# A four-layer block in one kernel: norms ordered ahead, zeros set later, half-size expert tiles, and a first head group stored ahead of the rest

## What was changed

Nine things are edited. (1) The constants are loaded from two issuing queues, and the rest of x after the late weights. (2) ScalarE runs one small Exp ahead of its work. (3) In the lead the first 32 of 128 partitions of the split Q and K are stored first, with a semaphore of their own; K and Q of group 0 wait only for those. (4) In the last attention passes some side jobs stand in other slots. (5) The zeros and marks of the units are set by GpSimd from slot 18 of the last pass on. (6) The first product of h (`hx`) is issued apart, before the second. (7) `h`, `hT` and the norm `ln2` of unit n+1 come before the position work of unit n-1 and the last jobs of unit n; the ScalarE half of the norm (`ln2a`) stays at the head of unit n+1. (8) The tiles that all have their rows at the end are cut: 25 tiles of 256 rows, then 21 of 128. (9) The transposes of the last attention outputs (`oT3`) go behind the first gate product.

```diff
-LATE_OUT = {"oT1": (22,), "oT2": (26,)}
+LATE_PASS = {"i": (19, 20, 21, 23), "g": (26, 28, 29, 30), "oT1": (22,), "oT2": (25,)}
+LATE_TANH = (19, 24, 31)
+ZEROS_AT = 18
-EARLY = (27, 28)
+EARLY = (26, 27)
...
-NTL = 2 * NT * P // MT + E - 1
+HALF = MT // 2
...
-LISTS = ((0, full_tiles(2)), (full_tiles(2), full_tiles(3)), (full_tiles(3), NTL))
+FULL = full_tiles(4)
+NTL = FULL + (2 * NT * P - FULL * MT) // HALF + E - 1
+LISTS = ((0, full_tiles(2)), (full_tiles(2), full_tiles(3)), (full_tiles(3), FULL), (FULL, NTL))
...
+def rows_of(i):
+    return MT if i < FULL else HALF
...
-    put(0, "fig_f", "fig_i", "fig_g")
+    put(0, "fig_f", "oT3", "fig_i", "fig_g", "hx.0", "hx.1")
     put(1, "attT")
-    put(0, "recur")
-    put(1, "proj")
-    put(0, "h.0", "h.1", "hT.0", "hT.1")
+    put(0, "recur", "h.0", "h.1", "hT.0", "hT.1")
     for n in range(len(UNITS)):
         o, last = n - 1, n == len(UNITS) - 1
-        put(n, "ln2")
         if n == 0:
-            put(1, "x1n")
+            put(n, "ln2", "ln2a")
+            put(1, "proj", "x1n")
+        else:
+            put(n, "ln2a")
...
+        put(n + 1, "hx.0", "hx.1", "h.0", "h.1")
         put(n, "A10.1", "A11.1")
-        put(n + 1, "h.0", "h.1")
+        put(n + 1, "hT.0", "hT.1", "ln2")
         put(o, "pos")
         if o >= 0:
             rows(o, 0, 1, 2, 3)
         if last:
             order.append(("list", 1, None))
-        put(n, "O0.1")
-        put(n + 1, "hT.0", "hT.1")
-        put(n, "O1.1", "on0.1", "on1.1")
+        put(n, "O0.1", "O1.1", "on0.1", "on1.1")
...
     for i in range(10, NTL):
+        if i == FIRST[-1]:
+            order.append(("list", 3, None))
         fetch(i)
...
+            FIRST_HEADS, OTHER_HEADS = slice(0, HG * HD), slice(HG * HD, P)
+            def store_heads(eng, b, hp, split, heads, done):
+                rows = qk_dram[b, :, heads, :, hp * HN:(hp + 1) * HN]
+                part = split[heads]
+                eng.dma_start(rows[0, :, 0:2], part[:, 0, 0].unsqueeze(1).to_broadcast([part.shape[0], 2, HN])).then_inc(done, 16)
+                eng.dma_start(rows[0, :, 2], part[:, 1, 0]).then_inc(done, 16)
+                eng.dma_start(rows[1, :, 0:2], part[:, 0:2, 1]).then_inc(done, 16)
+                eng.dma_start(rows[1, :, 2], part[:, 0, 1]).then_inc(done, 16)
... SyncE
-                loads = ((wqkvg, w_qkvg), (bqkvg, b_qkvg.partition_broadcast(P)), (qnw, qn_w.partition_broadcast(P)),
-                         (kscale, kn_w.partition_broadcast(P)), (const_sb, consts), (wo0, w_o0), (bo0, b_o0.partition_broadcast(P)),
-                         (wg3, w_gates), (ug3, u_gates), (bg3, b_gates), (c0, c_in))
+                loads = ((const_sb, consts), (wqkvg, w_qkvg), (c0, c_in), (bg3, b_gates), (ug3, u_gates))
...
-                store_splits(0, 0)
+                sp.wait_ge(split_ready, 1)
+                store_heads(sp, 0, 0, split, FIRST_HEADS, first_stored)
+                sp.wait_ge(first_stored, 2 * STORES)
                 load_group(0, 0, 0, False)
+                store_splits(0, 0, split, OTHER_HEADS)
+                store_splits(0, 1, FRONT2["split"], OTHER_HEADS)
+                sp.wait_ge(split_stored, 2 * STORES)
                 load_group(0, 0, 1, False)
... GpSimd
+                pool.wait_ge(probs_used, SLOTS * (2 * B - 1) + ZEROS_AT)
                 pool.wait_ge(gate_exp, 2 * B)
... VectorE
                         one.norm(2)
                         f.end()
+                        v.wait_ge(first_stored, 2 * STORES)
                         largest_scores(0, 0)
... ScalarE
+                loads = ((kscale, kn_w.partition_broadcast(P)), (qnw, qn_w.partition_broadcast(P)), (bqkvg, b_qkvg.partition_broadcast(P)),
+                         (wg3, w_gates), (wo0, w_o0), (bo0, b_o0.partition_broadcast(P)))
+                for dst, src in loads:
+                    act.dma_start(dst[:], src).then_inc(s_const, 16)
+                act.wait_ge(max_taken, 1)
+                act.activation(st_act[:], row_max[:, 0:1], ACT.Exp)
...
-                        act.dma_start(rows[0, :, 0:2], split[:, 0, 0].unsqueeze(1).to_broadcast([P, 2, HN])).then_inc(split_stored, 16)
-                        act.dma_start(rows[0, :, 2], split[:, 1, 0]).then_inc(split_stored, 16)
-                        act.dma_start(rows[1, :, 0:2], split[:, 0:2, 1]).then_inc(split_stored, 16)
-                        act.dma_start(rows[1, :, 2], split[:, 0, 1]).then_inc(split_stored, 16)
+                        store_heads(act, 0, 1, FRONT2["split"], FIRST_HEADS, first_stored)
                         act.wait_ge(s_zero, 4)
-                        act.wait_ge(split_stored, 2 * STORES)
+                        act.wait_ge(first_stored, 2 * STORES)
... TensorE
+                    elif job == "hx":
+                        h = 2 * (b0 + a) + hf
+                        k = bank(f"h.{u}.{a}")
+                        pe.matmul(ps[:, k], wh[:], xn1T[:, h * HN:(h + 1) * HN], start=True, stop=False)
...
-                        mm = pe.matmul(ps[:, k, (f % 2) * MT:(f % 2 + 1) * MT], up_of(i, f), xgT[:, i % 2], start=True, stop=True)
+                        mm = pe.matmul(ps[:, k, (f % 2) * MT:(f % 2) * MT + rows_of(i)], up_of(i, f), xgT[:, i % 2, 0:rows_of(i)], start=True, stop=True)
```

More of the change, by code:

```diff
@@ L72, in side_jobs @@
 def side_jobs(has_front, has_att, has_post):
-    times = AT if has_front else AT | LATE_OUT
+    times = AT if has_front else AT | LATE_PASS
     jobs = ["xT", "m0", "m1", "m2", "m3", "q", "k"] * has_front + ["attT", "wo", "x1T", "f", "i", "g"] * has_post
@@ L80, in side_parts @@
 def side_parts(jobs, slot):
-    times = AT if "xT" in jobs else AT | LATE_OUT
+    times = AT if "xT" in jobs else AT | LATE_PASS
     return [(job, part) for job in jobs for part, at in enumerate(times[job]) if at == slot]
@@ L126, in full_tiles, with placed_upto @@
     return rows // MT - (E * (MT - 1) // MT)
-LISTS = ((0, full_tiles(2)), (full_tiles(2), full_tiles(3)), (full_tiles(3), NTL))
-FIRST = tuple(first for first, _ in LISTS)
+FULL = full_tiles(4)
+NTL = FULL + (2 * NT * P - FULL * MT) // HALF + E - 1
+LISTS = ((0, full_tiles(2)), (full_tiles(2), full_tiles(3)), (full_tiles(3), FULL), (FULL, NTL))
+ALL_PLACED = 2
+FIRST = tuple(first for first, _ in LISTS[:ALL_PLACED + 1])
+def rows_of(i):
+    return MT if i < FULL else HALF
+def placed_upto(i):
+    return sum(16 * rows_of(j) // P for j in range(i % RESULTS, i, RESULTS))
 FRONT1 = ("x2T", "qf0", "qf1", "kf0", "kf1", "v", "kt0", "kt1")
@@ L235 @@
 ORDER = unit_order()
-ALONE = ("list", "rows", "home", "out", "ln2", "ln3", "ln3n", "rms", "rms2", "top2", "top2n", "recur", "x1n")
+ALONE = ("list", "rows", "home", "out", "ln2", "ln2a", "hx", "oT3", "ln3", "ln3n", "rms", "rms2", "top2", "top2n", "recur", "x1n")
 class Banks:
@@ L382, in build @@
                     turns = itertools.cycle((0, 1, 4))
-                flush = u == LISTS[-1][0]
+                flush = u == FIRST[-1]
                 turned = [u] * (u in FIRST) + [u + 1] * (u + 1 < NTL and u + 1 not in FIRST)
@@ L386, in build @@
                 late += down * flush
-                late += [(f"xT.{i}", 6 + i % 2 if i >= LISTS[-1][0] else 7) for i in turned]
+                late += [(f"xT.{i}", 6 + i % 2 if i >= FIRST[-1] else 7) for i in turned]
                 late += [(f"up0.{u}", 2 * (u % 2)), (f"up2.{u}", 2 * (u % 2) + 1)]
@@ L422, in build @@
         POST_STEPS = 1 + LN_STEPS + 1 + 2
-        CONST_LOADS = 11
+        CONST_LOADS, ACT_LOADS = 11, 6
         LATE_LOADS = 13
@@ L427, in build @@
         s_prep2 = sem("s_prep2"); we_loaded = sem("we_loaded"); late_zeros = sem("late_zeros")
-        lead_squares = sem("lead_squares")
+        lead_squares = sem("lead_squares"); first_stored = sem("first_stored")
         with ExitStack() as part:
@@ L621, in _ @@
                 sp.dma_start(X[:, 0:TB], x[0:N].rearrange("(t p) d -> p t d", p=P)).then_inc(x_first, 16)
-                loads = ((wqkvg, w_qkvg), (bqkvg, b_qkvg.partition_broadcast(P)), (qnw, qn_w.partition_broadcast(P)),
-                         (kscale, kn_w.partition_broadcast(P)), (const_sb, consts), (wo0, w_o0), (bo0, b_o0.partition_broadcast(P)),
-                         (wg3, w_gates), (ug3, u_gates), (bg3, b_gates), (c0, c_in))
-                assert len(loads) == CONST_LOADS
+                loads = ((const_sb, consts), (wqkvg, w_qkvg), (c0, c_in), (bg3, b_gates), (ug3, u_gates))
+                assert len(loads) + ACT_LOADS == CONST_LOADS
                 for dst, src in loads:
                     sp.dma_start(dst[:], src).then_inc(s_const, 16)
-                sp.dma_start(X[:, TB:], x[N:].rearrange("(t p) d -> p t d", p=P)).then_inc(x_rest, 16)
                 late_loads = ((wh, w_h), (uh, u_h), (bh, b_h), (wq1, w_q1), (wk1, w_k1), (wv1, w_v1), (wo1, w_o1), (fmq, fm_q), (fmk, fm_k),
@@ L635, in _, with store_splits @@
                 sp.dma_start(fb[:, 1:2], fb_k).then_inc(w_loaded, 16)
-                def store_splits(b, hp, split=split):
```

(47 more changed lines are left out.)

45 lines of the change are left out of this document (22 added, 23 removed).

## The computation

```python
x = x + L0_attn(layernorm(x))   # 16 heads of 8, RMS-normed Q and K, softmax over 1024 keys, sigmoid gate per head, then Wo + bo
x = x + L0_ffn(layernorm(x))    # recurrence over the 4 batch entries: c = f*c + i*g; then h = tanh(x@wo.T + c_final@uo.T + bo)
x = x + L1_attn(layernorm(x))   # 8 heads, feature map exp(+y), exp(-y); causal linear attention in chunks; RMS norm; Wo
x = x + L1_ffn(layernorm(x))    # sigmoid router, top 2 of 8 experts, gelu(x@W1+b1)@W2+b2 with F = 512, weighed by the gate
```

## Baseline

| | |
|---|---|
| median of 3 runs | 1069.41 us (1066.09 to 1069.82) |
| the profiled execution, its own time | 1074.45 us |
| span of its profile | 1072.6 us |
| TensorE (PE) busy | 940.4 us, 88% |
| ScalarE (ACT) busy | 681.0 us, 63% |
| VectorE (DVE) busy | 485.4 us, 45% |
| GpSimd (POOL) busy | 167.1 us, 16% |
| chain that ended last | PE 68%, DVE 10%, ACT 9%, issue 7%, DMA 3% |
| one load of an expert's weights | 578.0 KB, 4.0 us from issue to landing |

### One profiled run, no edit

The page is one execution under the profiler, slowest core; times in us unless marked ns, Lnnn a source line. Parts: engine busy times, 40 slices in busy tenths (PEclk is TensorE's granted clock), DMA queues, the critical chain, the costliest instruction groups (busy, mean ns, idle before and its releaser), DMA issues.

```text
span 1072.6 us, 19463 instructions
## 1 busy us (share of the span) xinstructions
PE 940.4 (88%) x6558; PEld 495.9 (46%) x6558; DVE 485.4 (45%) x1603; ACT 681.0 (63%) x923; POOL 167.1 (16%) x190
## 2 busy tenths in 40 slices
PE   3269999999999999999998997989898979899990
PEld 2123232333333333333332333667676768799990
DVE  5804316264263453463212317465857575622224
ACT  1058989888888888888987883433433434545550
POOL 3000000000000000000002000000333307577551
PEclk9569999999999999999999999999798979899995
DMA  6310331402302302303803300000000044578736
GB/s 159 121 55 2 99 111 59 149 2 90 121 0 88 120 0 100 108 32 108 255 26 108 100 1 0 2 1 2 19 25 18 25 159 137 167 238 252 231 120 235
DMA packets 64891, 97.78 MB, mean 91 GB/s; under 512 B 7966, under 2 KB 44581, under 8 KB 64809
## 3 DMA queue, kind: packets, MB, share of 16 engines
q1 hardware_dynamic: 59312, 86.31, 25.7%
q0 software_dynamic: 4544, 8.54, 2.3%
q10 hardware_dynamic: 960, 1.97, 0.5%
HBM read 54.05 MB, written 48.32 MB: 95 GB/s over the span
## 4 chain that ended last, share of the span: by engine, by line
PE 68%; DVE 10%; ACT 9%; issue 7%; DMA 3%; SPq 1%; ACTq 1%; DVEq 0%; POOL 0%; POOLq 0%
PE ps L1585 17%; PE ps L1571 14%; ACT prob L1344 7%; PE ps L1715 6%; PE ps L1700 6%; PE ps L1756 3%; PE ps L1791 2%; PE ps L1538 2%; PE ps L1679 2%; PE ps L1684 2%; PE ps L1535 2%; PE ps L1462 2%; PE ps L1484 2%; DVE st L1105 1%; ACT tg L1306 1%
## 5 line engine op out<-in xcount | busy, mean ns | idle before, releaser
L1344 ACT ACTIVATE prob<-ps 128x1024 f32<-128x1024 f32 x512 | 495.3, 1022 | 117.9 <-PE ps L1571 110.6
L1585 PE MATMUL ps<-prob,V_st 128*32 128x512 f32 x2048 | 276.3, 612 | 0.1
L1571 PE MATMUL ps<-QK_st 32*128 32x512 f32 x1024 | 207.0, 503 | 30.2 <-ACT prob L1344 13.9
L1571 PEld LDWEIGHTS ps<-QK_st 32*128 32x128 f32 x1024 | 79.4, 184 | 182.0 <-ACT prob L1344 143.0
L754 POOL COPY V_st<-VG 128x256 f32<-128x256 f32 (+1 forms) x16 | 6.7, 422 | 560.1 <-PE ps L1585 542.8
L813 POOL DMA_INDIRECT yrows<-prob,home_int x78 | 77.1, 989 | 43.7 <-issue 20.1
L805 POOL DMA_INDIRECT xrows<-xrow,idx x64 | 62.4, 975 | 71.5 <-DVE idx L1277 53.2
L1585 PEld LDWEIGHTS ps<-prob,V_st 128*32 128x32 f32 x2048 | 40.6, 108 | 64.3 <-issue 62.8
L1040 DVE RECIPROCAL rden<-ps 128x16 f32<-128x16 f32 x32 | 8.1, 254 | 123.6 <-PE ps L1625 123.6
L895 DVE TENSOR_TENSOR front<-ps,bqkvg 128x256 f32<-128x256 f32 x28 | 11.8, 423 | 78.5 <-PE ps L1484 73.1
L1226 DVE TENSOR_TENSOR prob<-ps,const_sb 128x512 f32<-128x512 f32 x64 | 39.7, 681 | 11.2 <-PE ps L1791 10.7
(11 more groups left out here) (315 smaller groups left out, 1313.8 us busy)
## 6 DMA issues: line engine op xcount, KB each, us to landing
xrows<-pad SPq DMA_DIRECT2D x8, 2376.0 KB, 9.5
QK_st<-packed_weights SPq DMA_DIRECT2D x21, 578.0 KB, 4.0
QK_st<-qk_rows SPq DMA_DIRECT2D x124, 96.0 KB
qk_rows<-split SPq DMA_DIRECT2D x14, 512.0 KB, 3.4
front<-packed_weights SPq DMA_DIRECT2D x12, 578.0 KB
packed_weights<-in_w SPq DMA_DIRECT2D x2, 2048.0 KB
prob<-yrows SPq DMA_DIRECT2D x8, 512.0 KB, 6.5
qk_rows<-split SPq DMA_DIRECT2D x14, 256.0 KB, 3.4
```

Of the source, the lines that this page charges most:

```text
L1344: act.activation(prob[:, n % PROBS], S[:, n % 2], ACT.Exp).then_inc(probs_ready, 1)
L1571: mm = pe.matmul(S[:, n % 2, j], K_st[rows, i, kt * P:(kt + 1) * P], Q_st[rows, i, qh * HN:(qh + 1) * HN], start=True, stop=True)
L1585: mm = pe.matmul(O[VW * j:VW * (j + 1), qh], V_st[:, i, kt, j], prob[:, (2 * slot + j // 2) % PROBS, j % 2], start=(kt == 0), stop=(kt == ...
```

## Expected

The prediction took TensorE to bound the kernel almost everywhere (88% busy, 68% of the chain of waits). Start 4, units 9, end of attention 2, expert tiles 9 and last scatter 1 gave 25 us, so 1044 us, range 1032 to 1058.

## Measured

The edit saved 1.0% of the run time.

| | before | after |
|---|---|---|
| median, same chip | 1069.62 us (1066.09 to 1073.45, 4 runs) | 1058.54 us (1057.16 to 1059.59, 4 runs) |
| ratio, 95% interval | | 0.9898 (0.9866 to 0.9929) |
| span of the profiled execution | 1072.6 us | 1057.5 us |

The kernel became faster by 11.1 us, with an interval of 7.6 to 14.3 us, against 25 us forecast. The two profiled executions lie 15.1 us apart, a little more than the medians; they are used to say where the time went, and the timed runs to say how much. The execution that was profiled before was a long one (1074.45 us by its own time, against a median of 1069.62), so differences of the two traces probably come out too large.

What follows compares the result with a forecast made beforehand.

Steps and rivals of the forecast that it cites:

- the half tiles: Expert stage: 14 full tiles become 21 of 128 rows, 52.2 us to 39.3 by columns; 9 of 12.9 us taken as gain.
- the reordered norm: Units after attention: norm before position work and last attention jobs lets TensorE work cover 12.2 us of waits; gain 9 us.
- 1 us at the end: End of the kernel: one scatter fewer, 0.97 us, gives 1 us.
- five tiles loaded ahead: Expert stage: loading ahead means the weight queue, 2.2 us per tile, costs only a part; 9 of 12.9 us kept.
- its way to slower: Expert stage: weight transfers and issuing make 128-row tiles cost 3.73 us each, 78.3 against 52.2 us; 1079 us; slower 0.05.
- The start: Before attention: constants on two issuing queues and a quarter of the partitions stored first; 4 us together.
- the first 2 us: Before the first TensorE work: two issuing queues for constants, and remaining x moved behind the late weights, give 2 us.
- The other 2 us: Before K is loaded: storing a quarter of the partitions first gives 2 us, if other stores do not slow that load.
- The end of attention: Last attention passes: the reshuffled jobs give 2 us at most.

## Afterwards

### Why the prediction was right in direction and wrong in size

The kernel was forecast 25 us faster, at 1044 us (range 1032 to 1058), and became 11.1 us faster, 1058.54 us (ratio 0.9898, 0.9866 to 0.9929). What made it faster is the half tiles and the lead: with full tiles put back alone it took 1065.35 us and with the old lead alone 1062.89 us, against 1058.87 us of a run beside them that has both, and the norm in its old order. What was missing, above all, is the reordered norm, forecast at 9 us and worth nothing: that same 1058.87 us is the kernel without it. The rest that was missing is in the half tiles, 6.5 us of the 10 forecast with the end.

- **The norm, the step that failed.** The prediction said that TensorE's 12.2 us of waiting for normalised rows would be covered, since the norm moves ahead of the position work and of the last attention products. That counted the work that now stands behind the norm on TensorE, and not what stands behind it on the other engines. VectorE's read of the position product now comes after the norm, and the PSUM bank of that product is the one that the last transposes of the unit need: 8.5 us of waiting in two units. ScalarE's half of the norm comes after its copies of those transposes: 3.5 us. With 3.5 us left of the old wait that makes 15.5 us, where it was 12.2 us. With the old order put back alone the kernel took 1058.87 us, the same within the noise. With the position work moved behind those transposes, and nothing else, it took 1054.53 us, both new waits were gone, and 10.0 us of waiting were left.
- **And 9 us were not there.** Even without the two new waits, VectorE needs 10 us from the last masks to the end of the norm, and TensorE has 6.5 us of work in that stretch. With the position work moved, each of three units still waits about 3.3 us for the norm, so the move in its best form takes 12.2 us of waiting to 10.0: 2.2 us and not 9. That this version is nevertheless 8.0 us shorter over three units than the old order is mostly TensorE doing the same work faster, in unit 2 46.89 us in place of 49.73 at a granted clock of 0.93 in place of 0.87; the prediction had no term for the clock, and what raised it was not tried.
- **Half tiles: columns right, the pace from another cause, size off.** Forecast were 9 us and 1 us at the end; the traces show 4.6 and 2.0 us, and the timed runs 6.5 us in all. TensorE's part came as forecast (0.89 us of up products for 1.73). The prediction let the weight transfers take the rest, at 2.2 us per tile, and five tiles loaded ahead. The pace is indeed 2.2 to 2.3 us, but that is luck: it is SyncE's own, two register reads and two issues per tile, one after the other, almost without waiting (2.32 us per tile on average; 21 tiles of that are 48.7 us, and the stage took 49.17). With half the weight bytes the stage got only 1 to 2 us shorter and SyncE's pace stayed, 2.31 us; with one register read and one run-time address less it got about 2 us shorter, since a loop of 8.7 us per four tiles (weight slot free, issue, rows landed, computed) lies at 2.18 us per tile. The prediction named issuing only in its way to slower, beside the weight transfers and at 3.73 us per tile; the term that was mis-sized is the 9 us, taken as if five tiles loaded ahead would hide part of such a pace over 21 tiles.
- **The start: right in sum, half by luck.** 4 us were forecast; first scores come 5.0 us earlier, and the old lead put back costs 4.0 us. For the first 2 us the prediction counted on two issuing queues for the constants. They moved TensorE's first load of weights from 13.56 to 13.28 us; another 1.0 us goes with the early Exp, which takes a table load of 1.28 us out of the way and had no term in the sum (read from the traces; no run took the two apart). The Trainium skill ("Trainium Kernel Development and Optimization", Key Constraints) says that issuing from several engines "only saves the sequencer's issue time", as all transfers share the same DMA engines. The trace agrees: with two queues the last constant still ended that wait, 0.3 us earlier. The other 2 us came as forecast: the store of a quarter of the partitions lands in 1.93 us in place of 4.52 and is issued faster; as allowed for, the load behind it became slower, 6.23 us for 5.03, with the other stores in flight. The 1.4 us that are left of the 5.0 are projection products that took 7.16 us in place of 8.56, which no edit touches.
- **The end of attention: as forecast.** At most 2 us were forecast; the last pass, with what follows it up to unit 0, is 1.4 us shorter. Unit 0 begins 3.7 us earlier than the lead explains, but the other 2.2 us lie in the seven passes before, whose length differs by up to 4 us between runs that have the same attention. No run took this part alone, so its size rests on the traces.

In the traces the parts add up: 5.0 + 3.7 - 0.9 + 0.7 + 4.6 + 2.0 = 15.1 us, the difference of the spans. Without the two pieces that vary as much between runs of the same code, 1.4 us of projection products and 2.2 us in the first seven passes, 11.5 us are left, near the timed 11.1 us; the timed difference has an interval of 7.6 to 14.3 us, so the parts are known only to a few microseconds.

### What to carry to other kernels

When a job is moved ahead on one engine, list what it is moved ahead of on every other engine, and which buffers those jobs give back: here a read of 0.17 us, put behind a norm, held a PSUM bank and ate the whole gain, 4.3 us by the timed runs. When tiles are made smaller, add up the issuing engine's fixed work per tile, register reads and issues, and the time of one turn of the buffer loop, beside the bytes and the columns; the slowest of them is the pace, and they may lie close together.

### What the runs showed of the hardware

A register read from SBUF on SyncE shows as 0.27 and 0.15 us and an issued transfer as 0.34 us, and with what lies between them two of each take 2.23 us per tile, more than the 1.87 us that TensorE takes for 128 rows of an expert (half of a full tile's 3.73). A row load of 66 KB took 3.9 to 5.1 us to land in the half tiles when it ended a wait, behind weights of 578 KB issued just before it, and 2.52 us, the one time that it did, behind weights of 289 KB. Constants issued from two engines in place of one moved the end of the wait for them by 0.3 us. And equal work of TensorE over one unit took 49.73, 48.17 and 46.89 us of busy time with granted clocks of 0.87, 0.90 and 0.93, in the runs with the old order, the change, and the later position work (means between the two levels of 1.2 and 2.4 GHz). So the later position work gained by shorter waits and, for the greater part against the old order, by TensorE's shorter busy time, which goes with the clock; what sets the clock was not tried.
